# Graph network on one core: the nodes' fourth update moves from the node pass into the four graph steps

**Trace summary.** The page is one execution under the profiler, slowest core; times in us unless marked ns, Lnnn a source line. Parts: engine busy times, 40 slices in busy tenths (PEclk is TensorE's granted clock), DMA queues, the critical chain, the costliest instruction groups (busy, mean ns, idle before and its releaser), DMA issues. The chain is left out here.

```text
span 5773.5 us, 60888 instructions
## 1 busy us (share of the span) xinstructions
PE 4122.0 (71%) x13293; PEld 2040.4 (35%) x13293; DVE 4012.2 (69%) x6524; ACT 2646.9 (46%) x4710; POOL 4101.5 (71%) x3995
## 2 busy tenths in 40 slices
PE   0049999888888799978997998899889951114541
PEld 0024454444444344434443444344344420001110
DVE  7779999888888777757775777677655555555431
ACT  2357777666666555545554555455433322220000
POOL 6767777776773477767776776777577757774777
PEclk9999999999999899999998999999999975555565
DMA  7854445666665444434443444455456643232321
GB/s 224 286 191 160 158 163 183 203 188 198 202 197 182 151 134 133 131 105 126 129 130 105 129 130 124 127 155 154 136 143 161 157 114 80 77 80 72 90 87 46
DMA packets 710172, 828.64 MB, mean 144 GB/s; under 512 B 166274, under 2 KB 366407, under 8 KB 709949
## 3 DMA queue, kind: packets, MB, share of 16 engines
q1 hardware_dynamic: 578013, 699.37, 37.5%
q0 software_dynamic: 129872, 125.48, 11.9%
q10 hardware_dynamic: 2064, 1.32, 0.1%
HBM read 417.10 MB, written 412.51 MB: 144 GB/s over the span
## 5 line engine op out<-in xcount | busy, mean ns | idle before, releaser
L439 POOL DMA_INDIRECT g_step<-f_rows,lab_i x1536 | 1585.7, 1032 | 574.7 <-issue 466.9
L1427 PE MATMUL step_p_w<-step_gT,wT 128*128 128x512 f32 x1176 | 607.0, 598 | 6.2 <-ACT step_wb L1466 6.2
L1518 DVE COPY_PREDICATED step_p_m<-step_mask,step_wb 128x512 f32<-128x512 uint8 x588 | 411.6, 700 | 250.3 <-ACT step_wb L1466 243.5
L793 POOL DMA_INDIRECT nd_g<-h_and_label,src_i x392 | 424.2, 1082 | 192.4 <-issue 114.6
L785 POOL DMA_INDIRECT nd_xg<-in_x,dst_i x392 | 451.1, 1151 | 139.2 <-issue 139.2
L812 POOL DMA_INDIRECT h_and_label<-slot,lab_at x392 | 422.1, 1077 | 147.8 <-issue 130.0
L439 POOL DMA_INDIRECT typed_g<-h_rows,lab_i x392 | 383.6, 979 | 153.8 <-issue 119.2
L439 POOL DMA_INDIRECT logits_g<-h_rows,lab_i x392 | 372.0, 949 | 152.1 <-issue 119.2
L2062 POOL DMA_INDIRECT out<-attend_o,last_i x392 | 382.9, 977 | 135.0 <-issue 119.1
L1466 ACT ACTIVATE step_wb<-step_p_w,bias 128x512 f32<-128x512 f32 x588 | 402.0, 684 | 109.7 <-PE step_p_w L1427 105.5
L1008 ACT ACTIVATE nd_zg<-nd_p_z,bias 128x512 f32<-128x512 f32 x392 | 268.3, 684 | 300.8 <-PE nd_p_z L874 297.7
(11 more groups left out here) (304 smaller groups left out, 10089.2 us busy)
## 6 DMA issues: line engine op xcount, KB each, us to landing
f_rows<-nd_ro SPq DMA_DIRECT2D x294, 256.0 KB
step_mask<-masks SPq DMA_DIRECT2D x392, 160.0 KB
h_rows<-nd_cen SPq DMA_DIRECT2D x98, 512.0 KB
step_fT<-f_turned SPq DMA_DIRECT2D x196, 256.0 KB
f_turned<-step_fn SPq DMA_DIRECT2D x147, 256.0 KB, 2.2
f_rows<-step_rows SPq DMA_DIRECT2D x147, 256.0 KB, 3.6
h_and_label<-nd_hx SPq DMA_DIRECT2D x49, 528.0 KB, 4.5
f_rows<-nd_h SPq DMA_DIRECT2D x49, 512.0 KB, 3.1
```

What stands on the lines that cost most here:

```text
L439: nc.gpsimd.indirect_dma_start(out=g[:, c % RING, j, :], out_offset=None, in_=table, in_offset=bass.IndirectOffsetOnAxis(ap=idx[:, 8 * c + ...
L793: nc.gpsimd.indirect_dma_start(out=g[:, c % RING, j, :], out_offset=None, in_=m.ht, in_offset=bass.IndirectOffsetOnAxis(ap=m.src_i[:, 8 * ...
L1427: pe.matmul(p_w[:], lhsT=m.wT[:, WK + k, :], rhs=gT[:, h], start=True, stop=True).then_inc(s_w, 1)
L1518: nc.vector.copy_predicated(p_m[h][:], mask[:, h, k + 1], wb[:, k - 1]).then_inc(s_sel, 1)
```

**Timings so far.**

| Stretch (us) | what runs | PE busy | DVE busy | ACT busy | POOL busy |
|---|---|---|---|---|---|
| 800 to 900 | node pass without the edge sum | 96.33 | 93.36 | 73.39 | 75.55 |
| 1600 to 1700 | node pass with the edge sum | 82.30 | 87.34 | 65.23 | 78.97 |
| 2900 to 3000 | graph step 1 | 91.02 | 72.56 | 53.98 | 77.09 |
| 3900 to 4000 | graph step 3 | 96.99 | 79.33 | 52.89 | 76.99 |
| whole span 5773.5 | | 4122.0 | 4012.2 | 2646.9 | 4101.5 |

**Computes.**

```python
h = relu(layernorm(x));  x = x + segment_sum(h[src] * edge_weight, dst)
h = relu(layernorm(x))
feat = h
for _ in range(4):                      # the second layer
    a = segment_sum((feat @ W[k].T + b[k])[etypes, src], dst)
    r = sigmoid(a @ w_ir.T + b_ir + feat @ w_hr.T + b_hr)
    z = sigmoid(a @ w_iz.T + b_iz + feat @ w_hz.T + b_hz)
    n = tanh(a @ w_in.T + b_in + r * (feat @ w_hn.T + b_hn))
    feat = (1 - z) * n + z * feat
x = x + feat
h = relu(layernorm(x));  x = x + typed_messages(h)      # third layer
h = relu(layernorm(x));  x = x + attention(h) + bias    # fourth layer
```

**Patch.** The node pass keeps three updates: six turns per pair, in the order update 1, update 3 of the pair two back, update 2 of the pair one back. It stores the third state, turned, to `f3n`, and the norm keeps its sums of x in `xsum`. The adding of x, the centering and the stores of the output leave the pass. Each graph step now takes 24 or 25 groups of nodes: an even iteration begins a group (three gate matmuls, two sigmoids, a tanh), the next one ends it (the update, and two sums on TensorE that also add x, the bias and the centering). The steps' gate and transform matmuls become two 64x64 matmuls each: `straight` on the diagonal quarters of the array, `crossed` on the others, with the two halves swapped in the gather. The extra increments ahead of the turns on TensorE (`settle`) are gone; a turn follows its wait directly.

```diff
+def straight(pe, out, weights, rows, start, stop):
+    for at in (slice(0, D), slice(D, P)):
+        mm = pe.matmul(out[at], lhsT=weights[at, at], rhs=rows[at], start=start, stop=stop)
+    return mm
+def crossed(pe, out, weights, rows):
+    for at, to in ((slice(0, D), slice(D, P)), (slice(D, P), slice(0, D))):
+        mm = pe.matmul(out[to], lhsT=weights[at, at], rhs=rows[at], start=True, stop=True)
+    return mm
...
+ORDER = ((0, 0), (0, 1), (2, 0), (2, 1), (1, 0), (1, 1))
...
             def body(j, summing):
-                for q in range(8):
-                    stage, t, u = slot(q)
-                    if live(two if stage else one, NI):
-                        gates(two if stage else one, stage, t, u)
...
+                for q in range(6):
+                    if is_live((j, q)):
+                        gates((j, q))
+                    if is_live(item(j, q, 3)):
+                        turn_out(item(j, q, 3))
...
-                settle(pe, s_tick)
...
+GROUPS_OF = ((0, 25), (25, 24), (49, 25), (74, 24))
...
         @block.tensor      (graph_round)
+                if old is not None:
+                    pe.wait_ge(s_nf4, old + 1)
+                    pe.wait_ge(s_npre, old + 1)
...
+                    rows_and_x(p_n, nf4, m.center, old).then_inc(s_np, 1)
...
-                    pe.matmul(p_m[h][:], lhsT=m.wT[:, WK, :], rhs=gT[:, h], start=True, stop=True).then_inc(s_w, 1)
+                    crossed(pe, p_m[h], m.wT[:, WK], gT[:, h]).then_inc(s_w, 1)
+                if new is not None:
...
+                    straight(pe, p_r, m.wT[:, HR], nf[:, new % 2], True, True).then_inc(s_ng, 1)
...
+                    straight(pe, p_n, m.wT[:, HN], nf[:, new % 2], True, True).then_inc(s_ng, 1)
+                if old is not None:
+                    pe.wait_ge(s_nf4b, old + 1)
...
+                    rows_and_x(p_r, nf4b, m.ident, old).then_inc(s_np, 1)
...
+            def rows_and_x(to, f, by, k):
+                pe.matmul(to[:], lhsT=m.ident[:], rhs=nx[:, k % 2], start=True, stop=False)
+                for b in range(4):
+                    mm = pe.matmul(to[:, b * P:(b + 1) * P], lhsT=f[:, b * P:(b + 1) * P], rhs=by[:], start=False, stop=b == 3)
+                return mm
...
         @block.vector      (graph_round)
+                if old is not None:
...
+                    nc.vector.tensor_tensor(ndif[:], ndif[:], nzg[:], ALU.mult).then_inc(s_ndif, 1)
...
+                    nc.vector.tensor_tensor(nf4[:], ndif[:], ncand[:], ALU.add).then_inc(s_nf4, 1)
                 if live(j - 2, C):
                     update(j - 2, h)
+                if old is not None:
...
+                    nc.vector.scalar_tensor_tensor(out=ncen[:, old % 2].rearrange("p (j d) -> p j d", d=D),
...
+                if new is not None:
...
+                    nc.vector.scalar_tensor_tensor(out=npre[:], in0=p_n[:], scalar=m.bias[:, B_HN:B_HN + 1], in1=nrg[:],
+                                                   op0=ALU.add, op1=ALU.mult).then_inc(s_npre, 1)
...
+                    nc.vector.tensor_tensor(ndif[:], nf[:, new % 2], ncand[:], ALU.subtract).then_inc(s_ndif, 1)
```

More of the change, by code:

```diff
@@ L520, in loop_twice, with pair_of, number, item @@
         turned(j, j < SUMMED)
-FIRST, SECOND = range(2)
-def slot(k):
-    return k % 2, k // 4, k // 2 % 2
+ORDER = ((0, 0), (0, 1), (2, 0), (2, 1), (1, 0), (1, 1))
+def pair_of(j, t):
+    return j - 2 if t == 2 else j - 1
+def number(j, t):
+    if is_below(j, 2):
+        return t
+    if is_last(j, NI + 2):
+        return 3 * j - 4
+    return 3 * j - 4 + (0, 2, 1)[t]
+def item(j, q, back):
+    return (j, q - back) if q >= back else (j - 1, q - back + 6)
+def is_live(at):
+    return live(pair_of(at[0], ORDER[at[1]][0]), NI)
+def one_before(at):
+    for back in range(1, 12):
+        prev = item(*at, back) if back <= 6 else item(at[0] - 1, at[1], back - 6)
+        if is_live(prev):
+            return prev
+    return None
 def nodes_and_sum(nc, m):
@@ L720, in body @@
                         load_sum(b, b)
-                store_rows(two, FIRST, 1, 1)
+                store_rows((j - 1, 3))
                 if summing:
@@ L724, in body @@
                     store_f0_rows(window(j, -1), 1)
+                store_rows((j - 1, 4))
+                if summing:
                     store_x1(window(j, 0), 0)
-                store_rows(one, FIRST, 0, 0)
-                store_rows(two, SECOND, 0, 0)
+                store_rows((j - 1, 5))
                 if summing:
                     store_f0_turned(window(j, -1), 1)
[L730 to L746, removed]
+                store_rows((j, 0))
+                store_rows((j, 1))
                 if summing:
                     store_f0_rows(window(j, 0), 0)
-                store_rows(two, SECOND, 0, 1)
+                store_f3(j, 0)
+                store_rows((j, 2))
                 if summing:
                     store_x1(window(j, 1), 1)
-                store_rows(one, FIRST, 1, 0)
+                store_f3(j, 1)
                 if live(j + 1, NI):
@@ L760, in _ @@
             for u in range(2):
-                sp.wait_ge(s_ros[FIRST][u], 32 * NI)
-                sp.wait_ge(s_ros[SECOND][u], 16 * NI)
+                for t in range(3):
+                    sp.wait_ge(s_ros[t][u], 16 * NI)
+                sp.wait_ge(s_f3s[u], 16 * NI)
             for k in range(2):
@@ L840, in _, with free, gates @@
         def _(pe):
[L841 to L845, removed]
+            def free(s, prev):
+                if prev is not None:
+                    t, u = ORDER[prev[1]]
+                    pe.wait_ge(s[u], number(prev[0], t) + 1)
+            def gates(at):
+                j, (t, u) = at[0], ORDER[at[1]]
+                n = number(j, t)
+                if t == 0:
+                    pe.wait_ge(s_f0, 2 * (j - 1) + u + 1)
@@ L868, in gates @@
[L868 to L881, removed]
-                settle(pe, s_tick)
[L883 to L893, removed]
-                        return [(s_ro[SECOND], 0 if last_pair_below else 2 * two + 2), (s_ro[FIRST], 4 * i + 2)]
-                    return [(s_x2, 0 if last_pair_below else 2 * two + 1), (s_ro[FIRST], 4 * i + 3)]
-                one = min(i + 1, NI - 1) if isinstance(i, int) else i + 1
-                dead = is_last(i, NI)
-                if (t, u) == (0, 0):
-                    return [(s_ro[FIRST], 4 * NI if dead else 4 * one + 1), (s_x2, 2 * (i - 1) + 2)]
-                if (t, u) == (0, 1):
-                    return [(s_ro[FIRST], 4 * NI if dead else 4 * one + 2), (s_ro[SECOND], 2 * i + 1)]
-                if (t, u) == (1, 0):
-                    return [(s_ro[FIRST], 4 * NI if dead else 4 * one + 3), (s_ro[SECOND], 2 * i + 2)]
-                return [(s_ro[FIRST], 4 * NI if dead else 4 * one + 4), (s_x2, 2 * i + 1)]
@@ new lines, in gates @@
+                elif t == 1:
+                    pe.wait_ge(s_f[u], number(j, 0) + 1)
+                    f = fT[:, 0, u]
+                else:
+                    pe.wait_ge(s_f[u], number(j - 1, 1) + 1)
+                    f = fT[:, 1, u]
+                prev = one_before(at)
+                free(s_r, prev)
+                pe.matmul(p_r[:], lhsT=m.wT[:, HR, :], rhs=f, start=True, stop=True).then_inc(s_gr[u], 1)
+                if not is_below(n, 1):
+                    pe.wait_ge(s_pre[u], n)
@@ new lines, in gates, with turn_out @@
+                pe.matmul(p_n[u][:], lhsT=m.wT[:, HN, :], rhs=f, start=True, stop=True).then_inc(s_gn[u], 1)
+                free(s_z, prev)
+                pe.matmul(p_z[:], lhsT=m.wT[:, HZ, :], rhs=f, start=True, stop=True).then_inc(s_gz[u], 1)
+            def turn_out(at):
+                j, (t, u) = at[0], ORDER[at[1]]
+                pe.wait_ge(s_f[u], number(j, t) + 1)
+                free(s_ro, one_before(at))
+                turn(pe, p_out, fT[:, t, u], m.ident[:]).then_inc(s_to[u], 1)
@@ new lines, in uses @@
+            def uses(j, summing):
+                out = []
+                for q in range(6):
+                    if summing and q in (0, 2) and live(window(j, q // 2 - 2), C):
+                        out.append((q, s_fc, window(j, q // 2 - 2) + 1))
+                    if summing and q in (1, 4) and live(window(j, q // 4), C):
+                        out.append((q, s_x1, window(j, q // 4) + 1))
+                    if q in (3, 5) and live(j, NI):
+                        out.append((q, s_f0, 2 * j + q // 5 + 1))
+                return out
@@ L906, in turn_in, with taken @@
+            def taken(j, q, summing):
+                here = [(s, n) for k, s, n in uses(j, summing) if k < q]
+                if not here:
+                    if is_below(j, 1):
+                        return
+                    before = TURN <= j - 1 < SUMMED if isinstance(j, int) else summing
+                    here = [(s, n) for k, s, n in uses(j - 1, before)]
+                if here:
+                    pe.wait_ge(*here[-1])
```

(177 more changed lines are left out.)

350 lines of the change are left out of this document (156 added, 194 removed).

**Predicted.** The prediction took GpSimd's gathers to bound the node pass and VectorE the graph steps. The pass gives back about 130 us and the steps cost 220 us, net +90 us: 5860 us, range 5660 to 5990.

**Effect.** The kernel now needs 11.9% more time.

The changed kernel takes 6462.05 us (median of four runs, 6458.19 to 6468.4), the kernel before 5773.88 us beside it: a ratio of 1.1193, with a 95% interval of 1.1173 to 1.1212. It is 688 us slower. The profiled execution took 6468.4 us, with a span of 6466.6 us.

The account below looks back on a forecast made before the run.

Parts of the forecast that it names:

- The direction: Whole kernel: net +90 us, with chances of 0.65 slower, 0.31 faster and 0.04 within 0.2%.
- VectorE decides: Graph steps: VectorE's work and unfilled waits, 9.5 + 2.3 us, make a chunk 11.8 us, 1.2 us more than the gathers allow.
- The 64-wide halves should not double it: Graph steps, TensorE: two half-width matmuls, four records, already run in 1.98 us at half clock, so they overlap.
- Only the node pass changes: 5640 us: Strongest opposing case: steps stay at the gathers' 10.6 us per chunk; kernel 5640 us; chance of faster 0.31.
- The node pass: 130 us were forecast: Node pass saving: 76 us of GpSimd's waits, some 27 us of tail, some 25 us of less contention.

**Why the prediction was wrong.**

**The main cause.** The graph steps became 759 us longer, because TensorE takes its queue in order, and the change put a wait and work between a chunk's first transform (the matmul of its gathered rows) and its reset gate, or ahead of that transform, where they lengthen the chain that each chunk must run through. The largest part is the wait of the first node sum for the nodes' fourth state, which stands in the queue ahead of the transform. In the changed kernel the trace puts down 332.6 us of idle TensorE to it, 3.39 us for each of the 98 groups (engine and operation that waited, what it waited for, total us, times):

```profile
  PE step_p_n L1490: 332.6, 98
```

With sums that read the early loaded third state, and all other work kept, the four steps became 436 us shorter (2910.8 to 2474.8 us). That is more than the idle time: the same matmuls kept TensorE busy for 2301.71 us of the steps with the wait and for 2170.57 us without it, at a granted clock of 0.92 and 0.97.

The remainder: in a kernel whose node groups are only loaded and stored the steps were another 190 us shorter (2284.8), so that much is left to the groups' own work; with the chunk's own reset and candidate gates also moved back ahead of its first transform, 111 us shorter (2173.4); the last 22 us down to the 2151.5 us of before are left to the rest, the 64x64 halves and the groups' transfers above all. These add up to 759 us; another order of the edits could split the sum differently. For the 190 us, whether the place or the amount of the groups' work counts is not shown: without the wait TensorE is busy for 2170.57 / 196 or 11.07 us per chunk, and a chunk took 2151.5 / 196 or 10.98 us in the kernel before.

**The direction** was forecast as the likelier one, slower with a chance of 0.65; the size, +90 us in a range up to 5990 us, missed by 600 us. The steps were to cost 220 us and cost 759, the node pass was to give 130 and gave 73. That the steps would lose more than the pass gives came true, but not for the reason given, so the right sign is in part luck.

**"VectorE decides"** was the step that failed: the prediction let VectorE set the pace of a step, with 9.5 us of its work per chunk and 2.3 us of waits that its new operations would not fill, 11.8 us in all. The work came as forecast, 236.56 us in 360 us with 25 chunks or 9.46 us each; the waits did not. VectorE stood still for the other 123.44 us, 4.9 us per chunk, and 76.1 us of that for the reset gate that comes from TensorE. A chunk took 17.03 and 11.55 us in turn, 14.3 on average. The prediction had named that both node sums stand in TensorE's queue ahead of the chunk's gates, but put the wait that this brings at nothing; it cost 436 us. Its place could be read from the code: the sum needs two VectorE operations (0.69 us each in the trace) that begin only after VectorE's last selection of the chunk before, and the first transform, queued behind the sum, then lets ScalarE, VectorE and TensorE wait in a circle.

The Trainium skill, "TensorE: Matmul & The Clock Gate", section "The mechanism", says that matmuls start and end in strict program order, while weight loads can be pulled ahead of them. The trace agrees on the order: the rows of one first transform were copied at 2303.04 us, and it began at 2308.06 us, after the sum ahead of it.

**"The 64-wide halves should not double it"**, that is, that two 64x64 matmuls take no longer than the 128x128 one they replace, held. With the node groups only loaded and stored and the chunk's own two gates early, turns waited for their gathers again, and the steps took 2173.4 us where they had taken 2151.5. Straight and crossed products even share the array: four products (first transform, node reset gate, second transform, node candidate gate) take from 2291.54 to 2293.58 us, 2.0 us, where four full matmuls at 0.86 us apart took 3.6 us in the kernel before (2294.00 to 2297.60).

**"Only the node pass changes: 5640 us"** was the other side: straight and crossed products share the array, VectorE's new work falls into its old waits, and the steps stay at the pace of the gathers. The sharing came, but it did not keep that pace, since a chunk's chain now set it.

**The node pass: 130 us were forecast, 73 us came.** The forecast took 76 us from GpSimd's waits for the pass, 27 us from the tail behind the last gather and 25 us from less contention, and held that the label scatter does not move. The pass without the edge sum did finish early, and TensorE then stood still for 104.87 us, until the scatter was done and the first gathers behind it:

```profile
905.60 2.05 PE L887 MATMUL nd_p_r<-nd_f0T,wT 128*128 128x512 f32 x2 [104.87 <-ACT nd_rg L1000]
```

But the terms were wrong. GpSimd's wait for the pass did not vanish, it was 96.3 us against 75.7; the wait behind the last gather was 105.3 us against 106.8. The scatter did move: the gathers of labelled rows, which follow it, begin at 891.3 us instead of 914.2, 22.9 us earlier. Their stretch, from first to last start, is 868.1 us instead of 906.5, 38.4 us shorter, and from there to the first turn of the steps it is 11.4 us less; together this is the 73 us. What GpSimd issues became faster: a label scatter took 1034 ns on average instead of 1077, a gather of labelled rows 999 instead of 1082, and from 880 to 1830 us a gather of x rows 1006 instead of 1149. That less contention is the reason fits, but no run shows it. Why the pass with the edge sum still makes GpSimd wait shows in TensorE's order of time in the changed kernel:

```profile
1502.88 1.09 PE L489 MATMUL nd_p_in<-ident,nd_xa 128*128 128x128 f32 x4 [5.15 <-DVE nd_x1T L1201]
1503.76 1.92 PE L945 MATMUL nd_p_s<-center,nd_x1T 128*128 128x128 f32 x8
...
1522.86 1.12 PE L489 MATMUL nd_p_in<-ident,nd_f0r 128*128 128x128 f32 x4 [5.15 <-DVE nd_x1T L1201]
```

Twice per pair of 38.5 us TensorE waits 5.15 us for the edge sum's result on VectorE. A pair has fewer turns now behind which that result could come in time; this is read from the code and not shown by a run. With x left unturned, so that the bank these turns share is free, the steps began at 1891.6 instead of 1918.2 us, only 27 us earlier: the centering then waits the same 5.15 us for the same result. What would free the pass was not tried.

**What to carry to other kernels.**

Filling an engine's idle share with work from elsewhere is free only if the work stands where the engine waits anyway. Before moving work, follow one iteration's chain through the in-order queues, and price every new wait at the place in the queue where it stands: a wait that left TensorE idle for 3.4 us ahead of a critical transform, 98 times, cost this kernel 436 us, more than half of its loss, though every engine was busy for a smaller share of the steps than before (TensorE 289.91 us of 360 instead of 338.19). Moving the first sum behind the chunk's first two transforms, with every instruction kept, gave 223 us back.

**What the runs showed of the hardware that was not expected.**

Four 64x64 products on four quarters of the array run at once: in the changed kernel (start, duration),

```profile
2291.54 0.65 PE L103 MATMUL step_p_m<-step_gT,wT 64*64 64x512 f32 x2 [1.86 <-ACT step_gT L1513]
2291.65 0.65 PE L96 MATMUL step_p_r<-step_nf,wT 64*64 64x512 f32 x2
```

the crossed pair of a transform and the straight pair of a gate begin 0.11 us apart. The Trainium skill, "TensorEngine Tiling (Array Packing)", section "Key Properties", says that different tiles can load weights and multiply in parallel; these rows agree.

A change of size is not free. A 128x128 matmul starts 0.96 us after a 64x64 pair of 512 columns (2308.97 to 2309.93 us, and 2316.65 to 2317.61, with no wait listed between them), where pairs of one size follow each other 0.86 us apart (2314.08 to 2314.94). Some 0.10 us per change is an estimate from these starts.

A short wait can cost more than its length. The same sum after the same 3.44 us of idle time took 2.08 us at 2304.67 and 1.12 us one pair of chunks later:

```profile
2333.26 1.12 PE L1490 MATMUL step_p_n<-step_nx,ident 128*128 128x512 f32 x2 [3.44 <-DVE step_nf L1576]
```

The granted clock in 2040 to 2400 us was 0.94 of full speed in the changed kernel and 1.00 before, so TensorE fell at times from 2.4 to 1.2 GHz after such waits. In the node pass with its 5.15 us waits it was 0.85 from 1500 to 1700 us, and 0.93 before.
